# Softplus and second norm on VectorE: one input kept in PSUM, and x1 plus beta on GpSimd for every group

**Profile.** The page is one execution under the profiler, slowest core; times in us unless marked ns, Lnnn a source line. Parts: engine busy times, 40 slices in busy tenths (PEclk is TensorE's granted clock), DMA queues, the critical chain, the costliest instruction groups (busy, mean ns, idle before and its releaser), DMA issues.

```text
span 190.1 us, 2679 instructions; the slowest of 8 cores (186.7 to 190.1 us)
## 1 busy us (share of the span) xinstructions
PE 144.9 (76%) x782; PEld 88.4 (47%) x782; DVE 149.6 (79%) x255; ACT 129.9 (68%) x315; POOL 129.5 (68%) x106
## 2 busy tenths in 40 slices
PE   6998958999355799547695663999768968869770
PEld 2435825476242266234453421675322666548640
DVE  4378899957499989599997649999997499964433
ACT  3445999774977587975679697148978076935932
POOL 0338237995589999989999997969989548400000
PEclk9999985558855559966699667599975796956655
DMA  5504485699575950263980002372000000000000
GB/s 96 172 0 101 93 141 159 142 211 217 131 162 163 231 146 0 27 140 124 205 207 3 0 15 70 76 138 57 0 0 3 0 0 28 2 5 14 27 28 14
DMA packets 10000, 15.91 MB, mean 84 GB/s; under 512 B 2561, under 2 KB 7297, under 8 KB 9986
## 3 DMA queue, kind: packets, MB, share of 16 engines
q1 hardware_dynamic: 9986, 15.75, 36.3%
HBM read 13.15 MB, written 2.59 MB: 83 GB/s over the span
## 4 chain that ended last, share of the span: by engine, by line
PE 29%; DVE 21%; ACT 20%; POOL 17%; issue 11%; DVEq 0%; POOLq 0%; ACTq 0%
POOL yc L1098 10%; DVE st L1268 10%; ACT dec L913 6%; POOL st L1077 5%; PE bank L510 3%; PE by_bank L604 3%; DVE st L1251 3%; ACT L983 3%; PE dec L735 3%; ACT L996 2%; PE by_bank L572 2%; PE bank L649 2%; DVE sp_t L1191 2%; PE dec L654 2%; POOL dtv L1107 1%
## 5 line engine op out<-in xcount | busy, mean ns | idle before, releaser
L1268 DVE TENSOR_TENSOR_SCAN st<-dec,st 128x996 f32<-128x996 f32 (+2 forms) x40 | 73.8, 1857 | 12.0 <-ACT dec L913 11.8
L1098 POOL TENSOR_TENSOR yc<-st,bc_rep 128x992 f32<-128x992 f32 (+2 forms) x39 | 70.7, 1822 | 15.3 <-DVE st L1268 15.3
L913 ACT ACTIVATE dec<-dt_rep,head 128x248 f32<-128x248 f32 (+2 forms) x156 | 58.7, 421 | 12.6 <-DVE st L1268 12.5
L1077 POOL TENSOR_TENSOR st<-du_rep,bc_rep 128x992 f32<-128x992 f32 (+2 forms) x18 | 35.6, 1978 | 0.0
L604 PE MATMUL by_bank<-yc,mid 128*32 128x248 f32 (+2 forms) x320 | 28.4, 441 | 2.0 <-POOL yc L1098 1.8
L1251 DVE TENSOR_TENSOR st<-du_rep,by_bank 128x992 f32<-128x992 f32 (+2 forms) x18 | 18.1, 1004 | 2.6 <-DMA du_rep<-du_rows 2.6
L510 PE MATMUL bank<-ht,wcx 128*128 128x248 f32 (+1 forms) x64 | 16.9, 429 | 0.0
L510 PEld LDWEIGHTS bank<-ht,wcx 128*128 128x128 f32 x64 | 13.7, 238 | 3.6 <-issue 1.6
L922 ACT ACTIVATE rs<-mv,eps 128x2 f32<-128x2 f32 (+2 forms) x14 | 4.1, 291 | 16.5 <-DVE mv L1289 10.2
L604 PEld LDWEIGHTS by_bank<-yc,mid 128*32 128x32 f32 x320 | 8.4, 126 | 14.4 <-issue 7.8
L649 PE MATMUL bank<-xm,tail 128*128 128x256 f32 (+3 forms) x18 | 7.9, 548 | 6.1 <-ACT u L837 3.9
(11 more groups left out here) (185 smaller groups left out, 265.2 us busy)
## 6 DMA issues: line engine op xcount, KB each, us to landing
dt_rep<-dt_rows SPq DMA_DIRECT2D x24, 124.0 KB, 3.9
du_rep<-du_rows SPq DMA_DIRECT2D x24, 124.0 KB, 4.1
bc_rep<-bc_rows SPq DMA_DIRECT2D x12, 186.0 KB, 4.3
tail<-in_tail SPq DMA_DIRECT2D x1, 800.0 KB, 6.7
dt_rows<-dtv SPq DMA_DIRECT2D x6, 124.0 KB, 1.8
du_rows<-duv SPq DMA_DIRECT2D x6, 124.0 KB, 1.9
bc_rep<-bc_rows SPq DMA_DIRECT2D x4, 156.0 KB, 3.5
dt_rep<-dt_rows SPq DMA_DIRECT2D x8, 62.0 KB, 2.3
```

The lines of the kernel that those rows point to most:

```text
L913: last = activate(cols[:, j, 1:], times[:, j, :], ACT.Exp, scale=a_cols[:, J * k + j, n:n + 1])
L1077: tt(segments(s)[:, :, 1:], replicas(du_rep, c)[:, :, k, :], bc_of(c)[:, 0, n, :].unsqueeze(1).broadcast_to([P, J, CH[c]]), ALU.mult).then ...
L1098: tt(products_of(s), segments(s)[:, :, 1:], bc_of(c)[:, 1, n, :].unsqueeze(1).broadcast_to([P, J, CH[c]]), ALU.mult).then_inc(cmul_done, 1)
L1268: nc.vector.tensor_tensor_scan(states, dec[s % 2][:, 0:size], states, 0.0, ALU.mult, ALU.add).then_inc(scan_done, 1)
```

**Timings so far.**

| | before |
|---|---|
| median of 3 runs | 192.13 us (191.65 to 192.28) |
| profiled execution, slowest core | 190.1 us |
| all cores in that execution | 186.7 to 190.1 us |
| VectorE busy | 149.6 us (79%) |
| ScalarE busy | 129.9 us (68%) |
| GpSimd busy | 129.5 us (68%) |
| TensorE busy | 144.9 us (76%) |
| VectorE steps of L1194 | 5, 7.4 us, mean 1486 ns |
| chain that ended last | PE 29%, DVE 21%, ACT 20%, POOL 17%, issue 11% |

**Task.**

```python
def layer(x):                                # per sequence, [1024, 128]
    h = layernorm(x) * norm_w + norm_b
    xi, z = split(h @ in_proj_w.T)           # 256 channels each
    u = silu(causal_conv4(xi) + conv_b)
    dt, B, C = split(u @ x_proj_w.T, [64, 80])
    dt = softplus(dt @ dt_proj_w.T + dt_proj_b)
    A = -exp(A_log)
    for t in range(1024):                    # 16 states per channel
        H = exp(dt[t] * A) * H + (dt[t] * u[t]) * B[t]
        y[t] = (H * C[t]).sum(-1)
    out = ((y + u * D) * silu(z)) @ out_proj_w.T + x
    x1 = layernorm(x + out)
    m = mix3(x1)                             # 3 neighbouring tokens
    idx = argmax(tanh(m @ Wo1 + bo1) @ Wo2 + bo2)   # one of 9 paths
    chosen = (m @ W1[idx] + b1[idx]) @ W2[idx] + b2[idx]
    f = layernorm(x1 + chosen) * gamma + beta
    return layernorm(x1 + f)
```

**Change tried.** For chunks 2 to 4, ScalarE writes one plus exp(-|v|) into the PSUM bank that held the projection, and so takes the relu out of that bank first. VectorE's first softplus step works in place in the bank, and its second reads the bank and writes the SBUF tile; the bank is freed by that second step, and no longer by the relu. Chunk 1 keeps its tiles in SBUF, with the new order on ScalarE. In the second norm VectorE's first step writes back into the bank instead of to SBUF, and its second step reads the bank and x1 plus beta from SBUF. GpSimd makes x1 plus beta for all four groups; before, TensorE made it for group 1 in the bank.

```diff
--- before.py
+++ after.py
@@ -43,8 +43,6 @@
 FFN_TILES = [None, (0, 2), (2, 5), (5, 7), (7, 8)]
 WIDE = max(b - a for a, b in FFN_TILES[1:])
 
-X1B_FROM = 2
-X1B_TILE = FFN_TILES[X1B_FROM][0]
 FFNS = [c for c in range(NC) if FFN_TILES[c]]
 
 HEAD = dict(ident=P, wx=DI, convb=BLK, normw=1, normb=1, alog=BLK * J * NG, dpar=BLK, mix=3, b1=3, wo2=PATHS,
@@ -240,7 +238,7 @@
         x1t = sb("x1t", [P, SEQ + 2])
         xm = sb("xm", [P, 2, WIDE * P])
         x1e = sb("x1e", [P, DM])
-        x1b = sb("x1b", [P, TILES - X1B_TILE, DM])
+        x1b = sb("x1b", [P, TILES, DM])
         w1m = sb("w1m", [P, 3, PATHS * PW + PW])
         hid = sb("hid", [P, 2, WIDE * P])
         hid8 = sb("hid8", [P, WIDE * P])
@@ -708,10 +706,6 @@
                 a, b = FFN_TILES[c]
                 for i, t in enumerate(range(a, b)):
                     mm(bank[:, i * DM:(i + 1) * DM], ident[:, :], x1[:, t, :], start=i == 0, stop=False)
-                    if c < X1B_FROM:
-                        plus = bank[:, (2 + i) * DM:(3 + i) * DM]
-                        mm(plus, ident[:, :], x1[:, t, :], start=False, stop=False)
-                        mm(plus, ones[0:1, :], beta[0:1, :], start=False, stop=False)
 
             def second(c):
                 bank = bank_of("Y", c)
@@ -872,11 +866,12 @@
                     steps.did(activate(y, bank[:, ks, :], ACT.Abs))
                     steps.wait()
                     steps.did(activate(y, y, ACT.Exp, scale=-1.0))
+                    activate(packed(dtv, c)[:, ks, :], bank[:, ks, :], ACT.Relu).then_inc(sp_relu, 1)
+                    act.wait_ge(sp_relu, dt_count(c, ks.start if c == 1 else 1))
                     steps.wait()
-                    activate(sp_t[:, ks, 0:CH[c]], y, ACT.Identity, bias=one[:, 0:1]).then_inc(sp_exp, 1)
+                    y1 = sp_t[:, ks, 0:CH[c]] if c == 1 else bank[:, ks, :]
+                    activate(y1, y, ACT.Identity, bias=one[:, 0:1]).then_inc(sp_exp, 1)
                     activate(sp_ln[:, ks, 0:CH[c]], y, ACT.Ln, bias=1.0).then_inc(sp_log, 1)
-                    relu = activate(packed(dtv, c)[:, ks, :], bank[:, ks, :], ACT.Relu)
-                    relu.then_inc(*((free_sem("dt", c), 1) if ks.stop == BLK else (sp_relu, 1)))
 
             def softplus_first(k):
                 act.wait_ge(dt_full, k + 1)
@@ -1102,8 +1097,8 @@
                 for k in (range(BLK) if c == 1 else (BLK - 1,)):
                     ks = slice(k, k + 1) if c == 1 else slice(0, BLK)
                     dt, du = packed(dtv, c)[:, ks, :], packed(duv, c)[:, ks, :]
-                    pool.wait_ge(sp_small, dt_count(c, k) - BLK)
-                    pool.wait_ge(*((sp_relu, BLK + 1) if c == 1 and k == 0 else freed("dt", c)))
+                    pool.wait_ge(sp_relu, dt_count(c, k))
+                    pool.wait_ge(*((sp_small, 1) if c == 1 and k == 0 else freed("dt", c)))
                     tt(dt, dt, sp_t[:, ks, 0:CH[c]], ALU.add).then_inc(dt_ready, 1)
                     pool.wait_ge(dt_ready, dt_count(c, k))
                     for i in range(BLK):
@@ -1155,11 +1150,11 @@
                     for i in range(3):
                         last = ts(w1m[:, i, :], w1, mix[:, i:i + 1], None, ALU.mult)
                     last.then_inc(w1m_ready, 1)
-                for c in range(X1B_FROM, NC):
+                for c in FFNS:
                     if q == past(c, "X1B"):
                         a, b = FFN_TILES[c]
                         pool.wait_ge(*freed("out", c))
-                        tt(x1b[:, a - X1B_TILE:b - X1B_TILE, :], x1[:, a:b, :],
+                        tt(x1b[:, a:b, :], x1[:, a:b, :],
                            beta[:, :].unsqueeze(1).broadcast_to([P, b - a, DM]), ALU.add).then_inc(x1b_ready, 1)
 
         @block.vector
@@ -1185,13 +1180,15 @@
 
             def softplus_small(c):
                 for k in (range(BLK) if c == 1 else (BLK - 1,)):
-                    part = (slice(None), slice(k, k + 1) if c == 1 else slice(0, BLK), slice(0, CH[c]))
-                    y, t_ = sp_y[part], sp_t[part]
+                    ks = slice(k, k + 1) if c == 1 else slice(0, BLK)
+                    part = (slice(None), ks, slice(0, CH[c]))
+                    y, t_ = sp_y[part], sp_t[part] if c == 1 else halves(bank_of("dt", c), CH[c])[:, ks, :]
                     dve.wait_ge(sp_exp, dt_count(c, k))
                     steps.did(stt(t_, t_, 1.0, y, ALU.subtract, ALU.subtract))
                     dve.wait_ge(sp_log, dt_count(c, k))
                     steps.wait()
-                    stt(t_, sp_ln[part], ln_one[:, 0:1], t_, ALU.subtract, ALU.subtract).then_inc(sp_small, 1)
+                    last = stt(sp_t[part], sp_ln[part], ln_one[:, 0:1], t_, ALU.subtract, ALU.subtract)
+                    last.then_inc(free_sem("dt", c) if k == BLK - 1 else sp_small, 1)
 
             def softplus_first(k):
                 cols = slice(0, CH[0])
@@ -1340,18 +1337,15 @@
             def norm2(c):
                 a, b = FFN_TILES[c]
                 src = second_source(c)
-                bank = bank_of("Y", c)
                 dve.wait_ge(mv_ready[2], FFNS.index(c) + 1)
                 for t in range(a, b):
-                    last = stt(s_[:, t, :], src(t), mv[2][:, t, 0:1], gamma[:, :], ALU.subtract, ALU.mult)
+                    last = stt(src(t), src(t), mv[2][:, t, 0:1], gamma[:, :], ALU.subtract, ALU.mult)
                 steps.did(last)
                 root_ready(2, FFN_TILES[c])
                 steps.wait()
-                if c >= X1B_FROM:
-                    dve.wait_ge(x1b_ready, c - X1B_FROM + 1)
+                dve.wait_ge(x1b_ready, FFNS.index(c) + 1)
                 for i, t in enumerate(range(a, b)):
-                    plus = x1b[:, t - X1B_TILE, :] if c >= X1B_FROM else bank[:, (2 + i) * DM:(3 + i) * DM]
-                    last = stt(s_[:, t, :], s_[:, t, :], rs[2][:, 0, t:t + 1], plus, ALU.mult, ALU.add)
+                    last = stt(s_[:, t, :], src(t), rs[2][:, 0, t:t + 1], x1b[:, t, :], ALU.mult, ALU.add)
                 last.then_inc(free_sem("Y", c), 1)
                 dve.wait_ge(*freed("Y", c))
                 statistics(3, FFN_TILES[c], lambda t: s_[:, t, :])
```

**Forecast.** The scan loop was taken to bound the kernel from about 50 to 140 us. Softplus 2.7 us less 0.3 us for GpSimd's sum gave 2.4 us, 2.1 us after ScalarE's absorption: 190.0 us, range 188.0 to 191.8.

**After the run.** Change in run time: -3.4%.

| | before | after |
|---|---|---|
| median, measured side by side | 191.89 us (191.34 to 192.28) | 185.39 us (185.02 to 185.68) |
| ratio after to before | | 0.9656 (95% interval 0.9627 to 0.9684) |
| spans of the cores in the profiled execution | 186.7 to 190.1 us, mean 187.9 | 179.8 to 183.4 us, mean 182.2 |
| VectorE busy | 149.6 us | 141.5 us |
| TensorE busy, matmul records | 144.9 us, 782 | 139.3 us, 774 |

The four matmuls that left TensorE stand in the trace as eight records, 782 against 774.

The account below looks back on a forecast made before the run.

Parts of the forecast that it names:

- 7.1 us less VectorE time: Softplus steps: VectorE time saved with one input in PSUM, 1.75 us in chunk 2, 2.6 in chunk 3, 2.7 in chunk 4.
- 0.9 us per chunk: Softplus of chunks 2, 3 and 4: the part of VectorE's saving expected on the path, 2.7 us in all.
- subtractions: From 2.7 us: 0.3 us off for GpSimd's new sum, then some absorbed by ScalarE between 97 and 112 us.
- GpSimd's waits for the result: GpSimd waiting for the softplus result: 0.61 us in chunk 2, 0.93 us in chunk 4, used to size the gain.
- 3.19 us for chunk 4's first step: Chunk 4's first softplus step with two SBUF inputs, half as many columns; uncontended 0.47 us expected with PSUM.
- GpSimd's new sum for group 1: Group 1's added sum costs about 0.7 us, mostly beside a stretch that ScalarE bounds: 0.3 us off.
- The second norm's operand: Second norm's steps: their change gains nothing that the end sees.
- What the relu costs: ScalarE's relu now comes before the value VectorE waits for, making it about 0.5 us later in the softplus.
- The 192.9 us that was feared: Rival: bank held longer delays in-order TensorE's sums and gates; with added GpSimd work 192.9 us; chance of slower 0.08.

**Why the prediction was right in its direction and wrong in its size.**

**What was forecast.** VectorE's softplus steps with two SBUF inputs are held by GpSimd's products, and one PSUM input frees them. Of 7.1 us less VectorE time 0.9 us per chunk reach the end, and 2.1 us are left after subtractions. Measured: 191.89 to 185.39 us, 6.5 us.

**Main cause.** The softplus steps of chunks 2 to 4 no longer wait for GpSimd. With only the softplus operand put back in SBUF, the rest of the change kept, the kernel took 192.93 us against 185.39 us. With the softplus part alone on the kernel before it took 187.17 us against 191.59 us beside it, 4.4 us of the 6.5.

**The mechanism was right.** Before, the second step took 2.40 us in chunk 2 on every core, and the first step of chunk 4 took 3.19 to 4.50 us; after, 0.73 and 0.40 us, with products running beside them as before. A step that read two SBUF tiles and wrote PSUM still took up to 4.28 us, one that read a single SBUF tile and PSUM never over 0.73 us: the two inputs decide. Each held step ended a fixed time after a product's end, 0.27 to 0.29 us with 248 columns and 0.53 to 0.54 us with 496. The Trainium skill, in "SBUF — State Buffer", section "Who interferes with whom", has a VectorE instruction with two SBUF inputs contend with a GpSimd instruction that reads SBUF, because its second input comes through a read interface that the two engines share; these traces agree.

**The step that failed: how much of a chunk's saving reaches the end.** The forecast took 0.9 us per chunk, mostly from GpSimd's waits for the result (0.61 and 0.93 us). But VectorE's own queue was the path. Behind the two steps stand the gate and the next scan, and before the change VectorE ran from the steps to that scan without a wait over 0.11 us, on every core and in all three chunks. So the scan comes earlier by what the steps lose, less what VectorE then waits for others. Between the two scans around the steps, mean of the cores, chunk 2 gave 1.0 us, chunk 3 gave 1.6 us and chunk 4 gave 2.6 us: 5.2 us of the 7.5 us that the steps lost, where the forecast had 2.7 of 7.1. Another 0.6 us came in chunk 3 one scan ahead of the steps, and its cause stays open. With PSUM used in chunk 4 alone the kernel took 189.87 us, 3.1 us less than with all in SBUF. Only chunk 2's 0.9 us was right.

**The VectorE saving was read from one core, and came out nearly right by luck.** The forecast had 3.19 us for chunk 4's first step, from the slowest core. Six of the eight cores had 4.16 to 4.50 us, because the step arrived in the first 0.5 us of a product and then stood through that one and the next. So VectorE's saving in chunk 4 was 3.65 us on average and not 2.7. In chunk 3 it was 2.1 us and not 2.6, as five cores had a first step that was hardly held (0.65 to 0.67 us). Chunk 2 had 1.7 us as forecast. The errors nearly cancel, so they do not explain the miss.

**The missing term: TensorE's matmuls and its clock.** The forecast counted GpSimd's new sum for group 1 as a loss of 0.3 us and put nothing for the four matmuls that leave TensorE. With that sum given back to TensorE the kernel took 188.17 us, 2.8 us more. The same move with the second norm of the other groups left in SBUF was worth 1.9 us (187.17 against 185.31 us). So the term is a gain of 1.9 to 2.8 us, and with the 4.4 us of the softplus part the smaller value nearly makes up the 6.5 us. With the four matmuls added back without use the kernel took 186.36 us, about 1.0 us more. The rest goes with the granted clock in two stretches. Ahead of scan 24 of the 40 it was 0.50 on all eight cores with the sum on TensorE and 0.79 to 1.00 on five of eight in the changed kernel, and scans 19 to 24 took 20.4 against 19.7 us. From scan 32 to 34 it was 0.63 to 0.64 on all eight against 0.78 to 0.98, and the two scans took 8.8 against 7.5 us; with the sum on GpSimd and the four matmuls added without use they took 7.9 us. That GpSimd's 0.73 us sum shifts the low stretches is what the runs show together; why it shifts them that way, and not the other, stays open.

**What was right or nearly so.** The second norm's operand brings nothing to the end: put back in SBUF for groups 2 to 4 the kernel took 185.31 us, as one step held for 1.0 us is given back by ScalarE two scans later. The bank held longer does cost: the change with all softplus tiles in SBUF took 192.93 us against 191.59 us for the kernel before. TensorE's masks, late behind that bank, and the sums after them are a wait of 1.0 us of VectorE between scans 24 and 25, there and in the changed kernel; the low clock ahead of scan 24 on all cores accounts for about 0.9 us (20.4 against 19.6 us from scan 19). What the relu costs ahead of the value that VectorE waits for was not run by itself. The 192.9 us that was feared from the bank's late release and the added GpSimd work lies beside this kernel's 192.93 us, which has the costs of the change without its gain; the low clock was no part of that fear.

**What to carry to other kernels.**

When one instruction form has very unequal durations and the long ones end a fixed time after another engine's instruction, it is a wait inside the busy time. Count the excess as idle time of that engine, look for it on all cores, and follow what stands behind it in that engine's own queue before asking who waits for its result. In a kernel where VectorE and GpSimd both stream from SBUF, take one of VectorE's two inputs from a PSUM bank that is free anyway, and do so for all steps of a pair: with only the second step changed the kernel took 191.91 us, and 1.0 us was left of 7.5. And a small term on TensorE is not priced by its own duration: four small matmuls moved to another engine, with the half-clock stretches that moved with them, were worth 1.9 to 2.8 us here.

**What the runs showed of the hardware.**

- A waiting VectorE step with two SBUF inputs mostly does not get its turn between two GpSimd products that follow each other closely. One stood through both: 4.50 us for 0.40 us of work, from 112.39 us, with products at 112.27 to 114.54 and 114.51 to 116.61 us. In the kernel before this happened in chunk 4 on all eight cores. It is not a rule: in chunk 3 a step from 80.67 us on core 0 got in after the first of two such products (end 81.64 us) and took 1.50 us, and the second product then took 2.57 us instead of 2.12. The Trainium skill, in "SBUF — State Buffer", section "SBUF: two separate sides", has whichever of the two starts first hold the ports that they share for the whole instruction, while the other blocks; here a step also waited for a product that started 2.1 us after it.
- The other direction exists and is short: a product that began during a first step took 2.46 us in chunk 2 of the kernel before and 2.12 us after the change.
- During an idle time of 3.80 us TensorE went from 2.4 to 1.2 GHz, and the same matmuls then took 2.08 us against 1.13, 1.03 against 0.59 and 1.22 against 0.71. GpSimd's sum of 0.73 us, and the 0.55 us by which it delays a scan, go with that stretch being off the path on five of eight cores, for 0.8 to 1.4 us each from scan 19 to 24.
